# One ScalarE instruction for all three places of the high keys, and the output of the maxima in SBUF

### What is the reference?

```python
q = _split_heads(layernorm(x), Wq, bq)          # 32 x 16 x 56 x 8
k = _split_heads(ctx, Wk, bk)                   # 32 x 16 x 1500 x 8
v = _split_heads(ctx, Wv, bv)
scores = jnp.einsum('bhqd,bhkd->bhqk', q, k) / jnp.sqrt(8)
scores = jnp.where(mask == 0, -1e9, scores)
probs = jax.nn.softmax(scores, axis=-1)
out = jnp.einsum('bhqk,bhkd->bhqd', probs, v)
x = x + out.transpose(0, 2, 1, 3).reshape(B, 56, 128) @ Wo + bo
x = x + bitlinear(gelu(bitlinear(layernorm(x), w1)), w2)
```

### Which lines change?

`high_keys` writes all three places of `keys` in one instruction (1500 columns in place of 1000), `low_keys` makes no copy on GpSimd, and the semaphore between that copy and the DMAs is gone. The elementwise output of the maxima no longer goes over their input in PSUM: it goes as bf16 into an SBUF buffer with one part for each bank, which shares its memory with the buffers of the first normalisation (in the lead pass it is the memory of `probs`, and in the first two passes it stays in PSUM).

```diff
--- before.py
+++ after.py
@@ -243,9 +243,10 @@
         wtern_bf = sb("wtern_bf", [128, 2, FF], BF16)
 
         x_rows = sb("x_rows", [PAIR, NT, D])
-        xn = sb("xn", [PAIR, 2, 4, D])
+        spare = sb("spare", [128, 2 * 4 * (D + PAIR)])
+        xn = spare[0:PAIR, 0:2 * 4 * D].rearrange("p (a r d) -> p a r d", a=2, d=D)
         xn_stat = sb("xn_stat", [PAIR, 12, 4])
-        xnt = sb("xnt", [D, 2, 4 * PAIR])
+        xnt = spare[:, 2 * 4 * D:].rearrange("p (a n) -> p a n", a=2)
         q_all = sb("q_all", [D, 2, B * SQ])
 
         ctx_sb = sb("ctx_sb", [KC, 2, NC, D])
@@ -270,6 +271,9 @@
         neg_max = sb("neg_max", [128, NPAIR])
         shift = sb("shift", [NPAIR, 2, SLOT], F32R)
         probs = sb("probs", [KC, NP, 2, HC])
+        early_junk = probs[:].rearrange("p n h c -> p (n h c)").bitcast(BF16)[0:MROWS, 0:NBANK * SEG]\
+            .rearrange("p (b k) -> p b k", b=NBANK)
+        max_junk = spare[:].bitcast(BF16)[0:MROWS, 0:NBANK * SEG].rearrange("p (b k) -> p b k", b=NBANK)
         pv_own = sb("pv_own", [128, 2, SQ])
         attn = sb("attn", [128, 2, 2, SQ])
 
@@ -306,7 +310,6 @@
         ctx_t_ready = sem("ctx_t_ready")
         k_full_ready = sem("k_full_ready")
         k_hi_ready = sem("k_hi_ready")
-        keys_copied = sem("keys_copied")
         k_lo_ready = sem("k_lo_ready")
         keys_placed = [[sem(f"keys_placed{p}_{n}") for n in range(NSEG)] for p in range(2)]
         vals_ready = sem("vals_ready")
@@ -452,8 +455,6 @@
                 made = made if isinstance(b, int) else sp.snap(made)
                 sp.wait_ge(k_lo_ready, made)
                 for g in range(2):
-                    if g == 1:
-                        sp.wait_ge(keys_copied, made)
                     for h in range(2):
                         src, dst = SLOT * h + GR * g, SLOT * h + GR * (1 - g)
                         sp.dma_start(keys[dst:dst + GR, p, 1 + g, at].bitcast(F32),
@@ -639,7 +640,6 @@
                 pool.tensor_tensor(k_lo[:, (p + n) % 2, :], k_full[:, (p + n) % 2, :],
                                    keys[:, p, 0, at].bitcast(F32), ALU.subtract)\
                     .then_inc(k_lo_ready, 1)
-                pool.tensor_copy(keys[:, p, 2, at], keys[:, p, 0, at].bitcast(F32)).then_inc(keys_copied, 1)
 
             def fold_bias():
 
@@ -716,8 +716,8 @@
                 at = slice(n * SEG, (n + 1) * SEG)
                 act.wait_ge(k_full_ready, NSEG * b + n + 1)
                 wait(act, scores_ready, NC * (b - 2) + NG * (n + 1))
-                act.activation(keys[:, p, 0:2, at],
-                               k_full[:, (p + n) % 2, :].rearrange("p (g k) -> p g k", g=1).to_broadcast([D, 2, SEG]),
+                act.activation(keys[:, p, :, at],
+                               k_full[:, (p + n) % 2, :].rearrange("p (g k) -> p g k", g=1).to_broadcast([D, 3, SEG]),
                                ACT.Copy).then_inc(k_hi_ready, 1)
 
             def exp(bt, j, how):
@@ -1187,7 +1187,13 @@
                     dve.wait_ge(mask_biased, NSEG * b + s + 1)
                 wait_bank_full(dve, slot, how, st)
                 dve.sem_inc(seg_begun, 1)
-                dve.tensor_tensor_reduce(ps_p[0:MROWS, BANK[how][slot], 0:SEG],
+                if how == "lead":
+                    junk = early_junk[:, BANK[how][slot], :]
+                elif how in ("first_even", "first_odd"):
+                    junk = ps_p[0:MROWS, BANK[how][slot], 0:SEG]
+                else:
+                    junk = max_junk[:, BANK[how][slot], :]
+                dve.tensor_tensor_reduce(junk,
                                          ps_p[0:MROWS, BANK[how][slot], 0:SEG],
                                          mask_bias[0:MROWS, p, s * SEG:(s + 1) * SEG].bitcast(F32), 1.0, LOWEST,
                                          ALU.add, ALU.max, seg_max[0:MROWS, 4 * h + r, s:s + 1])\
```

### What did one profiled run look like?

One profiled execution on the slowest core, in us unless ns is written; L12 is line 12 of the kernel. 1 busy time (PEld: TensorE's weight loads), 2 busy tenths in 40 slices (PEclk: granted clock), 3 DMA queues, 4 the chain that ended last, 5 costly groups with the idle time before them and its releaser, 6 DMA issues.

```text
span 929.4 us, 33993 instructions
## 1 busy us (share of the span) xinstructions
PE 851.8 (92%) x11724; PEld 639.2 (69%) x11724; DVE 785.6 (85%) x2597; ACT 705.8 (76%) x1272; POOL 305.7 (33%) x360
## 2 busy tenths in 40 slices
PE   3567889999999999999999999999999999999983
PEld 2254667777777777777777777777777777777672
DVE  4588578899898989899898989898898989998954
ACT  2445558979787888979787888979787888978672
POOL 8330242333333332333333332333333332323300
PEclk9589899999999999999999999999999999999997
DMA  5541123333233333333233333343233323340100
GB/s 135 120 107 48 38 61 97 87 90 86 67 89 82 90 88 96 84 98 84 64 89 82 88 87 95 84 101 84 65 89 82 88 83 95 87 106 23 37 2 6
DMA packets 78990, 74.01 MB, mean 80 GB/s; under 512 B 10240, under 2 KB 75248, under 8 KB 78960
## 3 DMA queue, kind: packets, MB, share of 16 engines
q1 hardware_dynamic: 77167, 72.78, 30.6%
q10 hardware_dynamic: 1793, 0.83, 0.3%
HBM read 47.97 MB, written 0.92 MB: 53 GB/s over the span
## 4 chain that ended last, share of the span: by engine, by line
PE 41%; DVE 26%; issue 19%; ACT 6%; SPq 2%; DMA 2%; DVEq 2%; POOL 0%; ACTq 0%; POOLq 0%
DVE ps_p L1190 11%; PE ps_p L836 6%; PE ps_v L952 6%; PE ps_p L832 5%; PE ps_p L890 5%; PE ps_p L905 5%; DVE seg_max L1190 4%; PE ps_p L829 4%; PE ps_p L918 3%; PE ps_p L911 3%; ACT L696 2%; ACT L729 2%; ACT probs L729 2%; DMA ctx_sb<-in_ctx_dram 1%; DVE row_stat L1014 1%
## 5 line engine op out<-in xcount | busy, mean ns | idle before, releaser
L1190 DVE CUSTOM_DVE_ANT_0 ps_p<-ps_p,mask_bias 120x500 f32<-120x500 f32 x768 | 502.7, 705 | 46.7 <-PE ps_p L890 30.2
L729 ACT ACTIVATE probs<-ps_p 125x448 f32<-125x448 f32 x768 | 356.4, 557 | 66.3 <-PE ps_p L918 63.7
L639 POOL TENSOR_TENSOR k_lo<-k_full,keys 128x500 fp32r<-128x500 f32 x96 | 127.5, 1328 | 249.3 <-ACT keys L719 244.7
L905 PE MATMUL ps_p<-qry_lo,keys 64*125 64x448 f32 x768 | 162.5, 418 | 13.7 <-ACT probs L729 4.4
L890 PE MATMUL ps_p<-keys,qry_hi 64*120 64x500 f32 x768 | 162.5, 443 | 11.5 <-DMA keys<-k_lo 6.0
L952 PEld LDWEIGHTS ps_v<-probs,vals 125*32 125x32 f32 x6144 | 145.1, 110 | 22.8 <-issue 22.6
L952 PE MATMUL ps_v<-probs,vals 125*32 125x112 f32 x6144 | 160.5, 260 | 0.3 <-ACT probs L729 0.3
L911 PEld LDWEIGHTS ps_p<-qry_hi,keys 64*125 64x125 f32 x1536 | 146.3, 184 | 8.8
L918 PE MATMUL ps_p<-own_query,mask_bias 57*125 57x448 f32 x768 | 145.0, 371 | 5.1 <-DMA own_query<-shift 5.1
L911 PE MATMUL ps_p<-qry_hi,keys 64*125 64x224 f32 x1536 | 146.0, 267 | 0.0
L905 PEld LDWEIGHTS ps_p<-qry_lo,keys 64*125 64x125 f32 x768 | 72.6, 182 | 69.4 <-DVE seg_max L1190 32.1
(11 more groups left out here) (125 smaller groups left out, 857.7 us busy)
## 6 DMA issues: line engine op xcount, KB each, us to landing
keys<-k_lo SPq DMA_DIRECT2D x384, 62.5 KB, 2.0
ctx_sb<-in_ctx_dram SPq DMA_DIRECT2D x31, 750.0 KB
mask_sb<-in_mask_Bx1xSxS_ik_dram SPq DMA_DIRECT2D x64, 328.1 KB
own_query<-shift SPq DMA_DIRECT2D x64, 1.8 KB
out_dram<-x_rows SPq DMA_DIRECT2D x16, 56.0 KB, 1.6
ctx_sb<-in_ctx_dram ACTq DMA_DIRECT2D x1, 750.0 KB
x_rows<-in_x_dram SPq DMA_DIRECT2D x1, 672.0 KB, 11.0
w_sb<-in_L_ffn_w_dram SPq DMA_DIRECT2D x2, 256.0 KB, 8.5
```

The lines of the kernel that those rows point to most:

```text
L639: pool.tensor_tensor(k_lo[:, (p + n) % 2, :], k_full[:, (p + n) % 2, :], keys[:, p, 0, at].bitcast(F32), ALU.subtract)\
L729: act.activation(probs[:, (c + NG * p) % NP, h], ps_p[0:KC, BANK[how]["S", c, h], 0:HC], ACT.Exp)\
L905: pe.matmul(score_bank(c, h, how), keys[rows, p, 0, at], qry_lo[rows, p, :, :], start=True, stop=False, skip_group_check=True)
L1190: dve.tensor_tensor_reduce(ps_p[0:MROWS, BANK[how][slot], 0:SEG], ps_p[0:MROWS, BANK[how][slot], 0:SEG], mask_bias[0:MROWS, p, s * SEG:(s ...
```

### What were the times without the change?

| what | before |
|---|---|
| median of three runs | 934.4 us (931.29 to 935.69) |
| the profiled execution, and its span | 931.15 us, 929.4 us |
| TensorE busy | 851.8 us (92%) |
| VectorE busy | 785.6 us (85%) |
| ScalarE busy | 705.8 us (76%) |
| GpSimd busy | 305.7 us (33%) |
| busy from 100 to 860 us: TensorE, VectorE, ScalarE, GpSimd | 742.4, 672.6, 630.8, 256.0 us |
| share of the chain of waits | PE 41%, DVE 26%, issue 19%, ACT 6% |
| the chain's largest lines | DVE L1190 11%, PE L836 6%, PE L952 6%, PE L832 5% |
| idle time of TensorE's weight loads at L905 that VectorE's maxima ended, 100 to 860 us | 30.3 us, 85 times |
| the same at L890 | 17.8 us, 34 times |
| the copy by GpSimd (L642), 96 times | 591 / 602 / 787 ns (least, median, most) |

### Did it help?

The kernel now needs 0.57% more time.

The changed kernel takes 939.75 us (median of 7 runs, 937.69 to 943.67) against 934.4 us (median of 7, 931.29 to 936.83): a ratio of 1.0057, 95% interval 1.0033 to 1.0081. It is slower by 5.35 us, a little over half a per cent. VectorE does less work than before, 763.6 us for 785.6, and ScalarE more, 740.0 us for 705.8; GpSimd falls from 305.7 to 247.5 us.

The account below looks back on a forecast made before the run. The prediction took VectorE's maxima to bound the even pass and mostly TensorE the odd. ScalarE's added time and VectorE's and bank-stall savings gave 934.4 + 14 - 9 - 2 = 937 us, range 922 to 948 us.

Parts of the forecast that it names:

- Dropping GpSimd's copy frees nothing: GpSimd, idle two thirds of the time: removing its 0.6 us copy (96 times) frees nothing that is waited for.
- An instruction of 1500 columns takes 0.41 us more: ScalarE's high keys: each instruction grows from 1037 ns by about 0.41 us, 96 times, 40 us in all.
- How much of it comes through: ScalarE's added time: 0.8 us ahead of the odd pass, perhaps half of one instruction ahead of the even; 13 to 16 us.
- of which perhaps half shows: The one longer high-keys instruction ahead of the even pass: perhaps half of its about 0.41 us lengthens the run.
- The other three cost nothing: ScalarE's longer instructions besides two ahead of the odd pass and one ahead of the even: no loss counted for them.
- What VectorE saves: VectorE's 768 maxima: 25 ns off each, some 22 per pair on the chain, 0.55 us per pair, 9 us in all.
- fewer stalls of TensorE on banks: TensorE's waits for banks: a little more saved beside the maxima's 9 us, entered in the sum as 2 us.
- The sum: Whole kernel: 937 us, hardly slower; chances 0.32 faster, 0.29 within half a per cent, 0.39 slower.
- The strongest way to the other side: VectorE's maxima: the PSUM write costs, steps 60 ns sooner, 1.3 us per pair, near 922 us; chance of faster 0.32.

### Why was the prediction right in its course and off in two terms?

The main cause of the slower time is ScalarE. Each of its 96 instructions for the high keys grew from 1037 to 1454 ns, and three of the six in a pair of batches stand in front of exponentials that TensorE needs to get its banks back. With the high keys and GpSimd's copy put back as they were (the maxima's output kept in SBUF) the kernel takes 922.55 us, with the whole change 939.75 us: 17.2 us. In the loop, whose body is a pair of batches and runs 14 times, that is 52.52 against 51.27 us a pair: 1.25 us, three times 0.417 us.

- **Dropping GpSimd's copy frees nothing.** Borne out. The kernel with the keys' change alone, which has no copy, is slower by 1.75% (1.0109 to 1.0241), and its maxima step no sooner than before. With the output in SBUF, ScalarE's three longer instructions account for the whole 1.25 us a pair, so that nothing is left that GpSimd's 58 us less could have bought. No run took the copy away without making ScalarE's instructions longer.
- **An instruction of 1500 columns takes 0.41 us more.** Right: 1454 - 1037 = 417 ns. The prediction read it from an instruction of the same width in the kernel before, the mask's sum of 1.45 us. The Trainium skill, VectorE: DVE Perf Modes, section "The TRN2 errata — SBUF-src ops pay a fixed extra latency per instruction", gives ScalarE, from SBUF to SBUF, 224 cycles and one per column at 1.2 GHz. By that the two widths take an estimated 1020 and 1437 ns; the trace has 17 ns more for each, and the same difference.
- **How much of it comes through.** This term was too small. The prediction let two of the six longer instructions through whole and half of a third, the one ahead of the even pass: 0.8 to 1.0 us a pair and 14 us in all. Measured are three whole: 0.83 us ahead of the odd pass and 0.41 us ahead of the even, 1.25 us a pair, 17.2 us in all. The step that failed is "of which perhaps half shows". The miss in the total looks smaller than that in a pair, as the prediction took a pair 16 times, and the loop has 14. Ahead of the even pass ScalarE runs from the high keys through two turned context tiles and the values to the first exponentials with 0.3 us of wait, and that wait did not shrink: 0.31 us with the output alone, 0.30 us in the changed kernel. TensorE's first scores of the pass wait for ScalarE's tiles themselves (0.22 us, behind the turned context, in the changed kernel), so this gap moves along with ScalarE and is no slack. That the delay runs through this wait is read from the trace, and no run changed that instruction alone.
- **The other three cost nothing.** Right, as the prediction left them out. With the wide instruction for the first third of each batch's keys alone, two of these three, a pair takes 51.29 us, against 51.27 us without any. With the last two thirds wide it takes 52.51 us, the whole loss. In the middle of the even pass the exponentials waited 1.14 us for TensorE with the narrow instruction and 0.72 us with the wide one; at the odd pass's end, behind two of these instructions, the wait fell from 2.96 to 2.12 us.
- **What VectorE saves.** Right in sum, off in its parts. The prediction took 25 ns off each maximum, 22 of them a pair, and another 2 us for fewer stalls of TensorE on banks, 11 us in all. Measured with the output's change alone: 35 ns a maximum (0.635 to 0.60 us), 0.79 us a pair, 922.55 us, about 10.5 us less than the kernel before in the same series (ratio 0.9885, 0.9829 to 0.9941). Some 22 maxima at 35 ns already make the 0.79 us, so nothing shows of the separate 2 us. That the sum came out is in part luck: one term was too small and the other took its place.
- **The sum.** 937 us was said, 939.75 us measured, and the range of 922 to 948 us holds it. Slower by over half a per cent had the largest of the three chances, 0.39. The measured 0.57% lies just above that half per cent, and its interval, 0.33 to 0.81%, takes in both sides of it. In the loop the two parts taken alone give +1.12 and -0.79 us a pair, together +0.33, and the changed kernel has +0.46. Most of the rest shows in the odd stretch: VectorE's shorter steps win 0.24 us there against the kernel before (30.59 to 30.35), but only 0.15 us once the keys are wide (31.33 to 31.18). That ScalarE then ends the waits at the pass's start would give this; it was not tested.
- **The strongest way to the other side** had a maximum 60 ns shorter and ended at 922 us. The output's place was indeed what cost, but with 35 ns and not 60. The 922 us are what the kernel takes with the output's change and without the keys'; that the two agree is luck, as that path also had ScalarE's loss in it.

### What carries over to other kernels?

Moving work from an idle engine to a busy one is judged by where in the busy engine's list it lands, not by its total: here three of every six longer instructions cost their whole added length, and the other three, in front of a wait for another engine, cost nothing. A short wait for an engine that itself waits for the delayed one moves along with the delay, and must not be counted as room for it. When a change has two parts, time them one at a time: this one hid a gain of 1.2% under a loss of 1.8%.

### What was not expected of the hardware?

A maximum that writes PSUM does not by itself hold up its successor. VectorE's timeline before:

```profile
458.38 0.69 DVE L1190 CUSTOM_DVE_ANT_0 ps_p<-ps_p,mask_bias 120x500 f32<-120x500 f32 x1 [0.17 <-PE ps_p L890]
458.98 0.14 DVE L1190 DVE_READ_ACCUMULATOR2_ANT seg_max<- 120x1 f32 x1
458.98 0.72 DVE L1190 CUSTOM_DVE_ANT_0 ps_p<-ps_p,mask_bias 120x500 f32<-120x500 f32 x1
459.62 0.14 DVE L1190 DVE_READ_ACCUMULATOR2_ANT seg_max<- 120x1 f32 x1
```

The first one, behind a wait, has its successor after 0.60 us, just as with the output in SBUF. The second, which starts together with the accumulator's read of the first, has it after 0.64 us. The whole trace bears this out. Of the maxima that another one follows without a wait, the 85 that start behind a wait all step 0.60 or 0.61 us, and of the 300 that start together with such a read none steps less than 0.63 us. With the output in SBUF 272 of the latter's 287 step 0.59 or 0.60 us, while in the same kernel's first two passes, whose output stays in PSUM, all eight step at least 0.63 us. The read takes 0.14 us where the output is in PSUM and 0.08 us where it is in SBUF, for bf16 and float32 alike. So the 35 ns come up only where an accumulator's read behind a write to PSUM is under way as the next maximum starts. Why the read is longer there is not shown.

The same section of the Trainium skill's VectorE: DVE Perf Modes gives a float32 `tensor_tensor` add as (N + 151) cycles at 0.96 GHz, an estimated 678 ns for 500 columns. The maximum, another operation with two tensors, comes within 4 ns of it with the output in SBUF (674 ns); the mean of 705 ns with the output in PSUM lies 27 ns above it.
